# Packed inputs, first splits without GpSimd and stored part by part, and the FFN one pair of steps later, in a recurrent attention block

### What does this kernel compute?

```python
def _L0_attn_ref(x, Wqkv, bqkv, Wr, br):
    xh = x.reshape(b, c, h, he).transpose(0, 2, 1, 3)
    qkv = jnp.einsum('bhce,ef->bhcf', xh, Wqkv) + bqkv
    q, k, v = jnp.split(qkv, 3, axis=-1)
    att = jnp.einsum('bhqe,bhke->bhqk', q, k) / jnp.sqrt(jnp.float32(he))
    mask = jnp.tril(jnp.ones((c, c), dtype=att.dtype), k=-1)
    att = jax.nn.softmax(att * mask, axis=-1)
    out = jnp.einsum('bhqk,bhke->bhqe', att, v)
    return out.transpose(0, 2, 1, 3).reshape(b, c, d) @ Wr + br

def _L0_ffn_ref(x, weight_fp8, bias, input_scale, weight_scale):
    x_q = jnp.clip(x / input_scale, -FP8_MAX, FP8_MAX)
    x_dq = x_q.astype(jnp.float8_e4m3fn).astype(x.dtype) * input_scale
    return jnp.einsum('bsi,oi->bso', x_dq, weight_fp8 * weight_scale) + bias

xn = _layernorm(x, axis=-1)
out = x + _L0_attn_ref(xn, ...) * _silu(_L0_ffn_ref(xn, ...))
```

### What does the change do?

The host now packs the weights and biases into two arrays (`early` with the block-diagonal weights of q and k and their biases, `late` with all the rest), and passes x and takes the output with the tokens of a block on the partitions, so that a partition's blocks lie side by side; before, GpSimd made the block-diagonal weights with masks, and ten small transfers loaded the rest. The first two pieces are measured in halves; their q and k are split by ScalarE and VectorE alone, from banks of their own, with one read of PSUM for the residue, and each part is stored as soon as it is there. GpSimd clears one operand buffer first and the other two after the splits. Statistics of batches 2 and 3 are taken in the first pair of the loop. The FFN of piece u is computed in pair u instead of two pairs earlier, and a buffer of three pieces keeps its scaled input. The suffix sums are scanned over the turned input, and multiplied by the v weight after; the bias of v goes into the bias of the last projection, and the input scale into the FFN weight.

```diff
+MEASURED = ((PB, CB), (0, PB), (CB, 2 * CB), (2 * CB, NBLK))
+XS = 3
...
-PREPARE = {"norm": 0, "fill xt": 3, "read xt": 4, "fill q": 12, "read q": 13, "mid q": 13, "low q": 15,
-           "fill k": 16, "read k": 19, "mid k": 19, "low k": 21, "split": 23, "scale": 23, "near": 26, "far": 29,
-           "rescale": 35, "fill v": NAU + 4, "read v": NAU + 5, "fill vt": NAU + 12, "read vt": NAU + 14,
-           "fill suf": NAU + 18, "read suf": NAU + 19, "fill ffn": NAU + 20, "read ffn": NAU + 21,
-           "gate": NAU + 28, "keep v": NAU + 5, "tanh": NAU + 23}
+PREPARE = {"norm": 0, "fill xt": 3, "read xt": 4, "scan": 8, "fill q": 12, "read q": 13, "mid q": 13, "low q": 15,
+           "fill k": 16, "read k": 19, "mid k": 19, "low k": 21, "split": 23, "scale": 22, "fill v": NAU + 4,
+           "read v": NAU + 5, "fill suf": NAU + 18, "read suf": NAU + 19}
+FFN = {"halve": 25, "near": 26, "far": 29, "fill ffn": NAU + 20, "read ffn": NAU + 21, "tanh": NAU + 23,
+       "gate": NAU + 28}
...
+            if what == "AU" and (u, par, of[0]) in MEASURE:
+                yield "SETUP", MEASURE[u, par, of[0]], None, ["measure"]
+            if what == "AU" and (u, par, of[0]) == STATISTICS:
+                yield "SETUP", 3, None, ["statistics"]
...
-FIRST = [("PREPARE", "norm", 0), ("SETUP", "measure", 1), ("PREPARE", "fill xt", 0), ("PREPARE", "read xt", 0),
-         ("PREPARE", "norm", 1), ("PREPARE", "fill xt", 1), ("PREPARE", "read xt", 1), ("SETUP", "measure", 2),
-         ("SETUP", "measure", 3)]
+FIRST = [("SETUP", "measure", 0), ("SETUP", "statistics", 0), ("PREPARE", "norm", 0), ("SETUP", "measure", 1),
+         ("SETUP", "statistics", 1), ("PREPARE", "norm", 1), ("PREPARE", "fill xt", 0), ("PREPARE", "read xt", 0)]
 for _p in range(AHEAD):
-    for _side in "qk":
-        FIRST += [("PREPARE", f"{_stage} {_side}", _p) for _stage in ("fill", "read", "mid", "low")]
-    FIRST.append(("PREPARE", "split", _p))
-BETWEEN = {("fill v", 0): -1, ("read v", 0): -1, ("scale", 0): -1, ("near", 0): -1, ("fill vt", 0): -1,
-           ("read vt", 0): 0, ("keep v", 0): -1, ("far", 0): 4, ("rescale", 0): 5, ("fill suf", 0): 1,
-           ("read suf", 0): 2, ("fill ffn", 0): 9, ("read ffn", 0): 10, ("tanh", 0): 12, ("gate", 0): 13,
-           ("fill v", 1): 7, ("read v", 1): 8, ("keep v", 1): 9, ("scale", 1): 8, ("near", 1): 27,
-           ("fill vt", 1): 11, ("read vt", 1): 12, ("far", 1): 28, ("rescale", 1): 31, ("fill suf", 1): 15,
-           ("read suf", 1): 17, ("fill ffn", 1): 32, ("read ffn", 1): 33, ("tanh", 1): 34, ("gate", 1): 36}
+    FIRST += [("PREPARE", f"{_stage} {_side}", _p) for _side in "qk" for _stage in ("fill", "read", "mid")]
+    if _p + 1 < AHEAD:
+        FIRST += [("PREPARE", "fill xt", _p + 1), ("PREPARE", "read xt", _p + 1)]
+    FIRST += [("PREPARE", f"{_stage} {_side}", _p) for _side in "qk" for _stage in ("third", "low")]
+    FIRST.append(("SETUP", "first operands", _p))
+FIRST += [("SETUP", "measure", 2), ("SETUP", "statistics", 2)]
+BETWEEN = {("scan", 0): -1, ("fill v", 0): 1, ("read v", 0): 1, ("scale", 0): 1,
+           ("fill suf", 0): 4, ("read suf", 0): 5,
+           ("fill v", 1): 7, ("read v", 1): 8, ("scan", 1): 9, ("scale", 1): 9, ("fill suf", 1): 12,
+           ("read suf", 1): 13}
+MEASURE = {(0, 0, 16): 3, (0, 1, 8): 4, (0, 1, 20): 5, (0, 1, 32): 6}
+STATISTICS = (1, 0, 6)
...
+            if isinstance(p, int) and p < AHEAD and kind != "xt":
+                return (st_ps[:, 0, :], st_ps[:, 1, :], st_ps[:, 2, :], pv_ps[:, :])[2 * p + (kind == "k")]
+            return pv_ps[:, :] if kind == "xt" and p == 1 else mix_ps[:, :]
...
-            def first_operands():
-
-                for p in range(AHEAD):
-                    store_split(p, slice(0, G))
-                    sp.wait_ge(S["split_stored"], SPLIT * (p + 1))
-                    load_operands(1 - p, 0, 0)
-                for p in range(AHEAD):
-                    store_split(p, slice(G, H))
-                sp.wait_ge(S["split_stored"], SPLIT * 2 * AHEAD)
-                for half in (1, 0):
-                    load_operands(half, 0, 1)
+            def first_operands(p):
+
+                tok, lanes = P * piece_block(p), slice(0, HE * G)
+                for c, ready in enumerate(("qk_hi", "qk_mid", "qk_low")):
+                    for side in range(2):
+                        sp.wait_ge(S[ready], 2 * p + side + 1)
+                        rows = split_dram[0, 0:G, :, c, :, bass.ds(tok, PT)] if side == 0 else \
+                            split_dram[1, 0:G, :, :, c, bass.ds(tok, PT)]
+                        part = parts(p)[lanes, side, c, :].rearrange("l (n t) -> l n t", n=1)
+                        sp.dma_start(rows.rearrange("h f n t -> (h f) n t"), part.to_broadcast([HE * G, NP3, PT]))\
+                            .then_inc(S["split_stored"], 16)
+                load_operands(1 - p, 0, 0)
+                if p + 1 == AHEAD:
+                    for n in range(AHEAD):
+                        store_split(n, slice(G, H))
+                    for half in (1, 0):
+                        load_operands(half, 0, 1)
 
             def load_operands(half, u, par):
 
                 t = 2 * u + par
-                if t == 2:
-                    sp.wait_ge(S["rows_set"], 4)
-                if t > 1:
-                    pieces = 2 * step_batch(u) + (1 if half else 2)
-                    sp.wait_ge(S["split_stored"], SPLIT * (AHEAD + pieces))
+                sp.wait_ge(S["rows_set"], 2 * min(t, OPS - 1) + 2)
+                pieces = 2 * step_batch(u) + (1 if half else 2)
+                sp.wait_ge(S["split_stored"], SPLIT * ((2 - half, 2 * AHEAD)[t] if t < 2 else AHEAD + pieces))
...
+            act.dma_start(w_early[:, :], early).then_inc(S["early_loaded"], 16)
+            act.dma_start(w_late[:, :], late).then_inc(S["late_loaded"], 16)
...
+                    if not later(p, AHEAD):
+                        return
+                    act.wait_ge(S["qk_res"], 2 * p + side - 1)
+                    act.activation(qk_f[:, side, :], small_bank("qk"[side], p), ACT.Identity,
+                                   bias=bqk[:, side:side + 1]).then_inc(S["qk_float"], 1)
+                elif stage in ("third q", "third k"):
+                    side = int(stage == "third k")
+                    act.wait_ge(S["qk_res"], 2 * p + side + 1)
+                    act.activation(parts(p)[:, side, 1, :], qk_r[:, side, :], ACT.Copy).then_inc(S["qk_mid"], 1)
+                elif stage == "scale":
+
+                    if p == 0:
+                        act.wait_ge(S["weights_used"], 1)
+                    if later(p, XS):
+                        act.wait_ge(S["fine_done"], p - XS + 1)
+                        act.wait_ge(S["half_done"], p - XS + 1)
+                    act.activation(xs[:, p % XS, :], turned(p)[:, :], ACT.Copy, scale=risc[:, 0:1])\
+                        .then_inc(S["xs_done"], 1)
+                elif stage == "halve":
+                    act.wait_ge(S["xs_done"], p + 1)
                     if later(p):
-                        act.wait_ge(S["qk_res"], 2 * p + side - 1)
-                    act.activation(qk_f[:, side, :], small_bank("qk"[side], p)[:, :], ACT.Identity,
-                                   bias=bqk[:, side:side + 1]).then_inc(S["qk_float"], 1)
-                elif stage == "scale":
-
-                    if later(p):
-                        act.wait_ge(S["fine_done"], p)
                         act.wait_ge(S["neg_done"], p)
-                    act.activation(xs[:, :], turned(p)[:, :], ACT.Copy, scale=risc[:, 0:1])\
-                        .then_inc(S["xs_done"], 1)
-                    act.wait_ge(S["xs_done"], p + 1)
-                    act.activation(xs_half[:, :], xs[:, :], ACT.Copy, scale=0.5).then_inc(S["half_done"], 1)
-                elif stage == "rescale":
-                    act.wait_ge(S["xq_done"], p + 1)
-                    if later(p):
-                        act.wait_ge(S["ffn_full"], p)
-                    act.activation(x_dq[:, :], x_q[:, :], ACT.Copy, scale=isc[:, 0:1]).then_inc(S["xdq_done"], 1)
-                elif stage == "keep v":
-                    act.wait_ge(S["v_done"], p + 1)
+                    act.activation(xs_half[:, :], xs[:, p % XS, :], ACT.Copy, scale=0.5).then_inc(S["half_done"], 1)
...
-                elif stage == "keep v":
-                    act.wait_ge(S["v_done"], p + 1)
+                    act.activation(xs_half[:, :], xs[:, p % XS, :], ACT.Copy, scale=0.5).then_inc(S["half_done"], 1)
+                elif stage == "read v":
+                    act.wait_ge(S["v_full"], p + 1)
                     if later(p, HELD):
                         act.wait_ge(S["v_op_ready"], 2 * p - 4)
                     act.activation(v_all[:, bass.ds(kept_block(p), PB), :, 0:HE],
-                                   v_p[:, :, :].rearrange("p n (h e) -> p n h e", e=HE), ACT.Copy)\
```

(145 more changed lines are left out.)

123 lines of the change are left out of this document (46 added, 77 removed).

### What did one profiled run look like?

One profiled execution on the slowest core, in us unless ns is written; L12 is line 12 of the kernel. 1 busy time (PEld: TensorE's weight loads), 2 busy tenths in 40 slices (PEclk: granted clock), 3 DMA queues, 4 the chain that ended last, 5 costly groups with the idle time before them and its releaser, 6 DMA issues.

```text
span 600.4 us, 12822 instructions
## 1 busy us (share of the span) xinstructions
PE 520.6 (87%) x4003; PEld 243.0 (40%) x4065; DVE 487.8 (81%) x854; ACT 456.1 (76%) x953; POOL 338.1 (56%) x695
## 2 busy tenths in 40 slices
PE   0527699999999999989999899989999899999994
PEld 0224253544344434544354434444354434443332
DVE  6878988898889888979899788978889788878513
ACT  0414269888997989877987789878987788788881
POOL 6450548627773667464954677474954736473641
PEclk9957579999999999999999999999999999999999
DMA  5068114202240306011420316021420303020001
GB/s 141 8 197 249 43 40 157 82 2 81 92 149 3 81 22 211 10 49 51 159 82 2 97 41 199 2 59 42 159 82 2 98 2 82 2 59 2 2 19 37
DMA packets 50884, 43.51 MB, mean 72 GB/s; under 512 B 4864, under 2 KB 50816, under 8 KB 50816
## 3 DMA queue, kind: packets, MB, share of 16 engines
q1 hardware_dynamic: 47600, 42.36, 23.5%
q10 hardware_dynamic: 3216, 0.33, 0.4%
HBM read 21.31 MB, written 20.97 MB: 70 GB/s over the span
## 4 chain that ended last, share of the span: by engine, by line
PE 61%; DVE 13%; ACT 10%; issue 10%; POOL 3%; DMA 1%; another core or an unknown queue 0%; ACTq 0%; POOLq 0%; DVEq 0%
PE pv_ps L841 18%; PE st_ps L822 16%; PE s_ps L808 15%; ACT probs L672 5%; DVE tops L1038 5%; PE mix_ps L738 4%; PE mix_ps L787 3%; PE mix_ps L750 2%; DVE xn L941 2%; POOL probs L1211 1%; ACT diag L648 1%; ACT top_t L662 1%; DVE scaled L1069 1%; POOL diag L1169 1%; ACT sums_t L679 1%
## 5 line engine op out<-in xcount | busy, mean ns | idle before, releaser
L672 ACT ACTIVATE probs<-st_ps 128x512 f32<-128x512 f32 (+2 forms) x624 | 321.1, 568 | 75.6 <-PE st_ps L822 56.3
L1038 DVE TENSOR_REDUCE tops<-s_ps 128x1 f32<-128x512 f32 (+4 forms) x496 | 293.8, 632 | 49.4 <-PE s_ps L808 45.9
L808 PE MATMUL s_ps<-k_op,q_op 96*128 96x128 bf16 (+3 forms) x1152 | 232.3, 281 | 17.3 <-DVE tops L1038 9.1
L822 PE MATMUL st_ps<-q_op,k_op 128*128 128x512 bf16 (+3 forms) x706 | 203.5, 325 | 1.0 <-ACT probs L672 0.4
L1211 POOL TENSOR_SCALAR_AFFINE_SELECT probs<-probs 128x128 f32<-128x128 f32 (+2 forms) x368 | 124.1, 349 | 112.8 <-ACT probs L672 109.8
L841 PE MATMUL pv_ps<-probs,v_op 128*32 128x512 f32 (+3 forms) x1536 | 163.6, 498 | 4.2 <-ACT probs L672 3.7
L808 PEld LDWEIGHTS s_ps<-k_op,q_op 96*128 96x128 bf16 x1152 | 99.8, 99 | 60.9 <-DVE tops L1038 23.0
L822 PEld LDWEIGHTS st_ps<-q_op,k_op 128*128 128x128 bf16 x768 | 67.9, 97 | 139.6 <-ACT probs L672 106.2
L648 ACT ACTIVATE diag<-s_ps 128x512 f32<-128x512 f32 x128 | 76.7, 599 | 14.1 <-PE s_ps L808 14.1
L1169 POOL TENSOR_SCALAR_AFFINE_SELECT diag<-diag 128x1024 f32<-128x1024 f32 x64 | 70.2, 1097 | 30.2 <-ACT diag L648 30.1
L1047 DVE TENSOR_REDUCE tops<-diag 128x8 f32<-128x1024 f32 x64 | 77.4, 1210 | 9.5 <-POOL diag L1169 9.5
(11 more groups left out here) (114 smaller groups left out, 449.1 us busy)
## 6 DMA issues: line engine op xcount, KB each, us to landing
split_dram<-qk_p SPq DMA_DIRECT2D x36, 384.0 KB, 3.5
q_op<-split_dram SPq DMA_DIRECT2D x32, 288.0 KB
k_op<-split_dram SPq DMA_DIRECT2D x32, 288.0 KB
x_all<-L_attn_x SPq DMA_DIRECT2D x4, 512.0 KB, 8.4
out<-y SPq DMA_DIRECT2D x8, 256.0 KB, 4.3
split_dram<-qk_p SPq DMA_DIRECT2D x6, 288.0 KB, 4.3
split_dram<-probs SPq DMA_DIRECT2D x6, 288.0 KB, 3.9
split_dram<-qk_p SPq DMA_DIRECT2D x6, 96.0 KB, 3.8
```

The lines of the kernel that those rows point to most:

```text
L672: act.activation(probs[:, buffer(n, t, RING, NAU), 0:w], st_ps[:, buffer(n, t, STBANKS, NAU), 0:w], ACT.Exp, scale=SCALE)\
L808: mm = pe.matmul(s_ps[:, buffer(n, t, SBANKS, NSU), c * w:(c + 1) * w], q_op[0:MROW, t % OPS, h, P * i:P * (i + 1)], k_op[0:MROW, t % OPS, ...
L822: mm = pe.matmul(st_ps[:, buffer(n, t, STBANKS, NAU), c * nq:(c + 1) * nq], k_op[:, t % OPS, h, P * kb:P * (kb + 1)], q_op[:, t % OPS, h, ...
L1038: dve.tensor_reduce(tops[:, half, i % 4, heads[0]:heads[-1] + 1, slot], s_ps[:, buffer(n, t, SBANKS, NSU), 0:len(heads) * nk * P].rearrang ...
```

### How long did it take before?

| what | value |
|---|---|
| time, median of 3 runs | 605.45 us (605.35 to 605.76) |
| the profiled execution's own time | 602.22 us |
| its span in the profile | 600.4 us |
| TensorE busy | 520.6 us (87%) |
| VectorE busy | 487.8 us (81%) |
| ScalarE busy | 456.1 us (76%) |
| GpSimd busy | 338.1 us (56%) |
| share of TensorE in the chain that ended last | 61% |
| DMA, mean | 72 GB/s |

### What was predicted before the run?

The prediction took a serial chain, with VectorE the limit before the first exp, to bound the part ahead, and TensorE the loop. Gains of 13 + 7 + 4 + 1 = 25 us took 605.45 to about 580 us, range 571 to 588.

### Did it help?

The kernel now needs 0.53% less time.

The changed kernel takes 600.99 us (median of 9 runs, 600.34 to 602.88) against 604.44 us for the kernel before in the same series: a ratio of 0.9947, 95% interval 0.9929 to 0.9965. It is faster by 3.4 us, where 25 were forecast. The profiled execution of the kernel before took 602.22 us, less than any of its nine timed ones (603.69 us at least), so the two profiled spans differ by 1.8 us only.

What follows compares the result with a forecast made beforehand.

Steps and rivals of the forecast that it cites:

- 20 us ahead of the loop: Ahead of the loop: 13 us from an earlier first maximum plus near 7 us between first maximum and first exp.
- 4 us in the loop: In the loop: v's four transposes go in six pieces, less two FFN products added in the last pairs; about 4 us.
- 1 us behind it: Output behind the loop: wider output rows give perhaps 1 us.
- the end of the first four normalised blocks: Before the first load: half the statistics, no GpSimd masks and shorter memsets end it near 9.5 us instead of 16.4.
- the first operand load: Ahead of the loop: issued at 21 us, 13 earlier, the split losing its second read and its GpSimd subtractions.
- the first maximum over scores: Ahead of the loop: kept at about 33 us, 13 earlier, as VectorE may wait on GpSimd's clearing.
- the first exp: End of the part ahead of the loop, at 79.32 us before; the 13 and 7 us gains come ahead of it.
- VectorE would wait on GpSimd's clearing of two operand buffers: Right after the splits: VectorE's statistics and setup may wait on it, so the first maximum stays at about 33 us.
- near 7 us for the FFN and the copy of v: First maximum to first exp, VectorE the limit: about ten passes like the 726 ns one leave, near 7 us.
- 1.09 us in each of six pieces: In the loop: price of v's four transposes that go, taken from their time ahead of the loop.
- The rival named in the prediction: In the loop: VectorE statistics and late FFN stall TensorE 3 to 4 us in eight pairs; near 608; slower: chance 0.03.

### Why was the prediction wrong?

The prediction had three parts: 20 us ahead of the loop, 4 us in the loop, 1 us behind it, for 580 us, with a range of 571 to 588, whose slow end was still 13 us short. The measured time was 600.99 us against 604.44, and the profiled spans were 598.6 and 600.4.

**Ahead of the loop it was nearly right.** It put the end of the first four normalised blocks at 9.5 us (9.5 measured, 16.4 before), the first operand load at 21 us (21.5 measured, 34.3 before), the first maximum over scores at 33 (32.7, 46.1 before), and the first exp 20 us earlier (17.5: 61.8 against 79.3). It had said that VectorE would wait on GpSimd's clearing of two operand buffers, and that came true: GpSimd clears them from 22.0 to 33.0 us, and VectorE, whose order is fixed, comes to the first maximum at 32.7 us, though its scores were done at 27.2. Beside the clearing two copies of 128x128 took 1.96 us, and the same two in the kernel before, with no clearing beside them, 0.42:

```profile
29.20 1.82 POOL L1110 MEMSET k_op<- 64x2048 f32 x1
29.32 1.96 DVE L924 COPY num<-count 128x128 f32<-128x128 f32 x2
...
39.79 0.42 DVE L930 COPY num<-count 128x128 f32<-128x128 f32 x2
```

The Trainium skill ("SBUF — State Buffer", "SBUF: two separate sides") has VectorE in its two-port modes, which fp32 copies within SBUF use, and GpSimd share one port pair under an exclusive lock, so that the later of the two blocks. The trace agrees, in those 1.96 against 0.42 us.

The 2.5 us that are missing ahead of the loop are missing behind the first maximum. The prediction took VectorE for the limit there and counted near 7 us for the FFN and the copy of v that leave it. VectorE's busy time fell by 6.6 us, but the stretch by 4.0, as VectorE now waits 6.8 us for TensorE's scores, where it had waited 2.2. So VectorE was the limit only while it held the FFN.

**The term that failed is the loop's: 4 us faster was forecast, with 1 us more behind it, and from the first exp to the end it became 15.7 us slower** (536.8 us, against 521.1). This is the main cause of the small gain, and it has two large parts, the FFN in the last two pairs (6.5 us) and the new path from v to the suffix sums (6.3 us). With the statistics, the first two pairs and the 0.9 us gained behind the last exp (1 was forecast) they come to about 15 of the 15.7 us. The runs separate the causes (the loop is 8 pairs of steps):

- *The FFN was moved, not removed: 6.5 us in the last two pairs.* The prediction counted the first two pieces' FFN as gone from the part ahead, and charged only TensorE's products, which comes to about 1.2 us a pair, at the far end. With the FFN two pieces earlier again the first exp came 6.1 us later and the last two pairs took 6.5 us less: 600.87 us against 600.99. What the prediction lacked were the waits. In the last pair (3.7 us of the 6.5) GpSimd's 1.26 us gate product stands before the masks, and TensorE waits 2.2 us for them in the last step, where little other work is left. In the pair before it (2.8 us) the products take 1.1 us, and TensorE waits 0.9 us for an exp as it does in every middle pair; the rest is not traced.
- *The copy of v went to a busy engine: 0.9 us in most pairs, 3 us in the measured time.* ScalarE comes to it about 1.0 us after the products end, behind an exp and a diagonal copy, while VectorE had come at once, and TensorE's next product in the shared bank waits 0.9 us. With VectorE as the copier the middle pairs fell from 68.4 to 67.5 us, and the kernel took 597.94 us. The prediction took v's passes off VectorE and did not ask who would now free the bank.
- *The transposes of v that went came back as products: nothing saved where 6.5 us were counted.* The prediction priced them at 1.09 us in each of six pieces, and took the late FFN's products off that to get its 4 us. The 1.09 us is their time ahead of the loop, where the granted clock was 0.50; in the loop, at 1.00, the four take 0.6 us. And the suffix sums, four transposes before (0.6 us), are now four products in eight records (1.1 us). With the whole old path put back (v read by VectorE, turned, its suffix sums scanned and turned back) the middle pairs took 67.2 us, against 67.1 before and 68.4 after, and the time from the first exp to the end fell by 6.3 us, v's copy included. As that path costs 3.6 us ahead of the loop, the kernel took 597.41 us.
- *Statistics in the second pair: 1.3 us.* For one square root of 0.22 us ScalarE loads its tables twice, 1.28 us each, and TensorE waits 1.6 us. With the statistics ahead of the loop that pair took 64.8 instead of 66.1 us. But they then cost 5.5 us ahead, and the kernel took 603.61 us: in the changed kernel this part of the change pays.
- *The first two pairs: about 2 us, open.* With that old path, the FFN and the statistics all put back they took 128.2 us, against 126.4 before and 131.5 in the changed kernel. The late rise of the clock explains little of it: the first 3 us of the loop ran at 0.50 of full clock in the changed kernel and 1.00 in the one with the FFN earlier, and pair 1 took 65.4 and 65.1 us.

**The rival named in the prediction was right that the loop would eat the gain, but had its causes in part and its size too large.** It said that statistics and the late FFN would stall TensorE by 3 to 4 us in each of eight pairs and end near 608. The loss was 2 us a pair on average. The statistics cost one pair and the late FFN the last two; the middle pairs stayed at 68.4 us with either of them put back, and lost their 1.3 us to the path of v, which the rival did not name. Still the measured time lies nearer to its 608 us than to the forecast 580, and it had a chance of 0.05 at most. The reason for the loss was in the prediction itself: the loop has TensorE busy 62.6 of 65 us, so what TensorE does or waits for there is paid in full.

**The parts do not add up, and most of what is missing lies ahead of the loop.** With VectorE's copy of v, the FFN two pieces earlier and the statistics ahead, all in one kernel, it took 595.29 us, 5.7 below the changed kernel, where the three alone gave -3.1, -0.1 and +2.6 us. In the profiled spans the gap is larger, 9.0 us, as the executions profiled for the first and the third were at the upper end of what their kernels took. Of it 6.3 us lie ahead of the first exp: v's copy alone makes it 1.2 us later, the FFN 6.1 and the statistics 5.5, but all three together 6.5. So the 5.5 us that moving the statistics saves hold only with the FFN late. Another 2.7 us are falls of the clock in the last pair (1.6 and 1.2 us), which follow the 2.15 us wait that the late FFN causes; with all three put back that wait is not there, nor is the fall.

### What carries over to other kernels?

Work moved from a slow start into a loop that one engine fills is not gone: price it at the place where it lands, with the waits that its last operation causes, and above all in the last turn, where nothing covers them. When a small operation frees a bank that the limiting engine needs next, give it to the engine that reaches it first, not to the one with the lower busy share. Take the price of a product at the clock of the stretch where it is saved, and count what replaces it. What two pieces of work cost ahead of a loop need not add: here 6.1 and 5.5 us alone came to 6.5 together, so a move that pays beside one neighbour has to be tried again beside another.

### What was not expected of the hardware?

- The same short wait of TensorE was followed by a lower granted clock in some kernels' traces and not in others. Four kernels hold a wait of 2.15 us in the last step, with full clock before it: the changed one, and those with v copied by VectorE, with the statistics ahead, and with the old path from v. In the second and the third of these the clock fell after it (a stretch of 3 us with TensorE busy 1.38 us, then one granted 0.57; 1.22 us, then 0.65). In the other two it stayed at full. The changed kernel, after 0.85 of 3 us:

```profile
581.00:584.00 3.00, 0.85 (x9) 0.19 (x8) 1.89 (x3) 0.90 (x3) 3.00 (x7) 1.00 0.23 87
584.00:587.00 3.00, 2.62 (x30) 1.20 (x26) 0.00 (x0) 1.70 (x4) 1.68 (x5) 1.00 0.03 5
```

The kernel with the statistics ahead:

```profile
584.00:587.00 3.00, 1.22 (x8) 0.41 (x5) 2.48 (x4) 2.08 (x6) 3.00 (x5) 1.00 0.22 87
587.00:590.00 3.00, 2.58 (x14) 1.28 (x15) 0.17 (x1) 0.51 (x1) 1.69 (x7) 0.65 0.00 0
```

- A product of 128x128 in fp32 stands in the trace as two matmuls of 275 ns, and a transpose of the same size as one of 272 ns, so a transpose replaced by a product doubles the count (four to eight, 0.6 to 1.1 us).
